# Where the three later steps of a pipelined quantization are issued on VectorE

**Trace summary.** How to read it: one execution, slowest core, us unless ns; L and a number is a source line. 1 busy time by engine, 2 the same in 40 slices (tenths; PEclk the granted TensorE clock), 3 DMA queues, 4 the chain that set the end, 5 groups by cost and what they waited for, 6 DMA issues and landing times. The chain is left out here.

```text
span 7690.8 us, 63486 instructions; the slowest of 8 cores (7624.9 to 7690.8 us)
## 1 busy us (share of the span) xinstructions
PE 5087.0 (66%) x21894; PEld 2428.1 (32%) x21894; DVE 2221.9 (29%) x2790; ACT 1502.4 (20%) x2439; POOL 365.9 (5%) x620
## 2 busy tenths in 40 slices
PE   1666249997888767757777736888888332444467
PEld 1222124443333333324343313434434221111122
DVE  4100450001111132022221045555544566211100
ACT  4555320000000121012222002222222232000000
POOL 0111000001111100000000000000000000000000
PEclk9887569998999878877877867999999555666789
DMA  7999421111111111221111214333331893222245
GB/s 227 294 315 318 148 65 52 54 37 44 42 42 40 54 55 48 81 73 50 50 37 38 81 60 167 130 128 129 130 130 66 233 271 104 65 73 76 77 112 133
DMA packets 665414, 832.70 MB, mean 108 GB/s; under 512 B 434960, under 2 KB 518032, under 8 KB 608144
## 3 DMA queue, kind: packets, MB, share of 16 engines
q1 hardware_dynamic: 468368, 501.45, 21.6%
q0 software_dynamic: 49792, 268.47, 10.1%
q10 hardware_dynamic: 146944, 58.73, 2.8%
HBM read 702.66 MB, written 125.83 MB: 108 GB/s over the span
## 5 line engine op out<-in xcount | busy, mean ns | idle before, releaser
L1262 PE MATMUL PS_SC<-AF 128*128 128x512 bf16 x2048 | 804.5, 393 | 61.4 <-PEq L1192 61.4
L1268 PE MATMUL PS_SC<-AF 128*128 128x512 bf16 x2048 | 803.0, 392 | 0.0
L1623 PE MATMUL PS_SC<-AF 128*128 128x512 bf16 x2048 | 597.0, 453 | 79.2 <-DMA AF<-TOUT 45.7
L901 PE MATMUL PS_C<-AF 128*128 128x512 f32 (+3 forms) x768 | 426.8, 647 | 316.0 <-ACT AF L981 313.4
L650 PE MATMUL PS_D<-AF 128*128 128x512 bf16 x2304 | 538.0, 396 | 136.2 <-ACT AF L670 136.2
L650 PE MATMUL PS_C<-AF 128*128 128x512 bf16 x2304 | 536.2, 395 | 97.2 <-ACT AF L670 66.1
L745 PE MATMUL PS_C<-AF 128*128 128x512 bf16 x1536 | 345.2, 386 | 151.6 <-DVE AF L720 151.6
L179 ACT ACTIVATE AF<-AF 128x2048 f32<-128x2048 f32 x192 | 366.4, 1909 | 271.3 <-DMA AF<-wgv 178.9
L868 PE MATMUL PS_SC<-AF 128*128 128x512 f32 (+1 forms) x640 | 340.3, 672 | 75.8 <-DMA AF<-Qscr 53.3
L650 PEld LDWEIGHTS PS_D<-AF 128*128 128x128 bf16 x2304 | 232.2, 101 | 436.6 <-issue 187.4
L1623 PEld LDWEIGHTS PS_SC<-AF 128*128 128x128 bf16 x2048 | 223.6, 115 | 427.4 <-issue 311.7
(11 more groups left out here) (161 smaller groups left out, 5555.3 us busy)
## 6 DMA issues: line engine op xcount, KB each, us to landing
AF<-wgv POOLq DMA_DIRECT2D x128, 1024.0 KB, 8.7
AF<-wgv SPq DMA_DIRECT2D x128, 1024.0 KB, 4.9
AF<-wout POOLq DMA_DIRECT2D x64, 1024.0 KB, 7.5
AF<-wout SPq DMA_DIRECT2D x64, 1024.0 KB, 7.5
AF<-TOUT SPq DMA_DIRECT2D x512, 128.0 KB, 2.5
AF<-wo SPq DMA_DIRECT2D x128, 256.0 KB, 6.1
HMID<-AF POOLq DMA_DIRECT2D x128, 256.0 KB, 2.7
TOUT<-AF ACTq DMA_DIRECT2D x128, 256.0 KB, 6.2
```

The lines of the kernel that those rows point to most:

```text
L901: te.matmul(self.PS_C.ap()[:, qlo * 128:512], self.af(VB0 + (h % 3) * 2048 + kt * 128, 128), self.af(PTB0 + (kt % 2) * 512 + qlo * 128, 51 ...
L1262: te.matmul(psv, self.bap(2 * AQ1T + c * 1024 + qt * 128, [[1, 128]]), self.bap(2 * (TT0 + mp * 8192) + c * 512, [[1, 512]]), start=(c == ...
L1268: _l = te.matmul(psg, self.bap(2 * AQ1T + c * 1024 + qt * 128, [[1, 128]]), self.bap(2 * (TT0 + mp * 8192 + 4096) + c * 512, [[1, 512]]), ...
L1623: _l = te.matmul(self.PS_SC.ap()[:, qt * 512:(qt + 1) * 512], self.bap(2 * AQ2T + oc * 1024 + (qtg0 + qt) * 128, [[1, 128]]), self.bap(2 * ...
```

**Starting point.**

| | us |
|---|---|
| median of 2 timed runs (7657.95 and 7844.25) | 7751.1 |
| the profiled execution's own time | 7692.36 |
| its span, slowest core (core 3; the others from 7624.9) | 7690.8 |
| TensorE busy, all stages | 5087.0 |
| VectorE busy, all stages | 2221.9 |
| first transpose of the stage p7 (L1609) starts at | 6381.0 |
| last transpose of the stage p7 starts at | 7349.8 |
| matmuls of p7 (L1623), 2048 of them | 597.0 |
| TensorE idle ahead of transposes of p7 until the last rounding operation (L220), 123 times | 568.4 |
| ScalarE idle until transposes of p7, 126 times | 880.2 |

**Task.**

```python
def _act_quant(a):
    scale = QB / jnp.clip(jnp.max(jnp.abs(a), axis=-1, keepdims=True), 1e-05)
    q = jnp.clip(jnp.round(a * scale), -QB, QB) / scale
    return _ste(a, q)
def _bitlinear(x, w):
    return jnp.einsum('bsd,od->bso', _act_quant(x), _weight_quant(w))
...
value, gate = jnp.split(gv, 2, axis=-1)
h = value * jax.nn.silu(gate)          # 8192 wide
h = _bitlinear(h, w_out)               # 8192 -> 2048: the stage p7
return residual + h
```

**Patch.**

`rp_pipe` returns `feed` and `flush`. Before, `feed` for tile k did the first operation of tile k, then the compare of tile k-1, the cast of tile k and the final combine of tile k-1; the waits for the load of tile k and for transpose k-2 stood ahead of the call. Now `feed` first does the final combine of tile k-1, then the two waits (handed in as `pre`), then the first three operations of tile k, each waiting for the one before. The operations, their number and sizes, and all other engines' programs stay as they were.

```diff
-        def s2s3(item):
-            p, src, scale_col, dst_b, m1 = item
+        def s3(item):
+            p, dst_b, m2 = item
+            v.wait_ge(P.sems["VH"], m2)
+            v.scalar_tensor_tensor(
+                P.bap(dst_b, [[1, cols]]),
+                P.af(zoff(p, 1), cols).bitcast(I32), -128.0,
+                P.af(zoff(p, 2), cols), ALU.add,
+                ALU.add).then_inc(P.inc("DV", 1), 1)
+
+        def feed(pre, src, scale_col, dst_b):
+            prev = st["pend"]
+            if prev:
+                s3(prev)
+            p = st["p"]
+            st["p"] ^= 1
+            pre()
+            m0 = P.vmark(v.tensor_scalar(P.af(zoff(p, 0), cols), src, scale_col,
+                                         128.0, ALU.mult, ALU.add))
+            v.wait_ge(P.sems["VH"], m0)
+            m1 = P.vmark(v.tensor_copy(P.af(zoff(p, 1), cols).bitcast(I32),
+                                       P.af(zoff(p, 0), cols)))
             v.wait_ge(P.sems["VH"], m1)
             m2 = P.vmark(v.scalar_tensor_tensor(
                 P.af(zoff(p, 2), cols), P.af(zoff(p, 0), cols), -0.5,
                 P.af(zoff(p, 1), cols).bitcast(I32), ALU.add, ALU.is_gt))
-            return m2
-
-        def feed(src, scale_col, dst_b):
-            p = st["p"]
-            st["p"] ^= 1
-            m0 = P.vmark(v.tensor_scalar(P.af(zoff(p, 0), cols), src, scale_col,
-                                         128.0, ALU.mult, ALU.add))
-            prev = st["pend"]
-            m2p = s2s3(prev) if prev else None
-            v.wait_ge(P.sems["VH"], m0)
-            m1 = P.vmark(v.tensor_copy(P.af(zoff(p, 1), cols).bitcast(I32),
-                                       P.af(zoff(p, 0), cols)))
-            if prev:
-                pp, _, _, pdst, _ = prev
-                v.wait_ge(P.sems["VH"], m2p)
-                v.scalar_tensor_tensor(
-                    P.bap(pdst, [[1, cols]]),
-                    P.af(zoff(pp, 1), cols).bitcast(I32), -128.0,
-                    P.af(zoff(pp, 2), cols), ALU.add,
-                    ALU.add).then_inc(P.inc("DV", 1), 1)
-            st["pend"] = (p, src, scale_col, dst_b, m1)
+            st["pend"] = (p, dst_b, m2)
...
-                            lp = f"L{k % 4}"
-                            v.wait_ge(self.sems[lp], c0[lp] + 16 * (k // 4 + 1))
-                            if k >= 2:
-                                v.wait_ge(self.sems["PE"], PEn[("T", k - 2)])
+                            def pre(k=k):
+                                lp = f"L{k % 4}"
+                                v.wait_ge(self.sems[lp], c0[lp] + 16 * (k // 4 + 1))
+                                if k >= 2:
+                                    v.wait_ge(self.sems["PE"], PEn[("T", k - 2)])
                             hm = self.af(HM2 + (k % 4) * 512, 512)
-                            rp_feed(hm, self.SC2.ap()[:, i:i + 1], 2 * AQN[k % 2])
+                            rp_feed(pre, hm, self.SC2.ap()[:, i:i + 1],
+                                    2 * AQN[k % 2])
```

More of the change, by code:

```diff
@@ L204, in s2s3 @@
                 P.af(zoff(p, 1), cols).bitcast(I32), ALU.add, ALU.is_gt))
-            return m2
-        def feed(src, scale_col, dst_b):
-            p = st["p"]
-            st["p"] ^= 1
-            m0 = P.vmark(v.tensor_scalar(P.af(zoff(p, 0), cols), src, scale_col,
-                                         128.0, ALU.mult, ALU.add))
-            prev = st["pend"]
-            m2p = s2s3(prev) if prev else None
-            v.wait_ge(P.sems["VH"], m0)
-            m1 = P.vmark(v.tensor_copy(P.af(zoff(p, 1), cols).bitcast(I32),
-                                       P.af(zoff(p, 0), cols)))
-            if prev:
-                pp, _, _, pdst, _ = prev
-                v.wait_ge(P.sems["VH"], m2p)
-                v.scalar_tensor_tensor(
-                    P.bap(pdst, [[1, cols]]),
-                    P.af(zoff(pp, 1), cols).bitcast(I32), -128.0,
-                    P.af(zoff(pp, 2), cols), ALU.add,
-                    ALU.add).then_inc(P.inc("DV", 1), 1)
-            st["pend"] = (p, src, scale_col, dst_b, m1)
+            st["pend"] = (p, dst_b, m2)
         def flush():
             prev = st["pend"]
[L229 to L238, removed]
+            if prev is not None:
+                s3(prev)
             st["pend"] = None
```

**Estimate beforehand.** It took block 1 to be bound by exposed load latency and rounding, with TensorE idle before transposes. From about 7690 us, gains of about 350 us (block 1) and 30 us (block 0) gave 7310 us, range 7230 to 7430.

**Effect.** Change in run time: -4.8%.

The changed kernel took 7430.55 us (median of 11 runs, 7290.26 to 7792.29); the kernel before took 7782.68 us beside it (median of 10, 7650.6 to 8145.84). The ratio is 0.9518, 95% interval 0.945 to 0.9585: faster by 4.8%. The profiled execution took 7296.73 us, its span 7295.2 us (before: 7692.36 and 7690.8). In about half of all executions, with every kernel here, the cores of one die, or of both, ran at a lower granted clock; they widen the medians, the ratio leaves them out, and for two of the experiments block times are taken from cores 4 to 7, which were not so affected.

A forecast was written before the change was run, and what follows sets the result against it.

The forecast's parts named there:

- Gain in block 1: Block 1: each tile finishes on its own, earlier-issued load, so 64 periods each lose 5.5 us, about 350 us.
- The work of a group, 5.4 us: Block 1's new period: 16 matmuls at 0.29 us, read from block 2, and a transpose take about 5.4 us.
- The chain, 6.3 us: Block 1: load issue to transpose k stays about 6.3 us, 6.0 plus some 0.3 for four dependent operations, spanning two group ends.
- Gain in block 0: Block 0: waiting for transpose k-2 ends, four dependent operations need about 2.5 us; 64 times 0.45, about 30 us.
- The way to no gain: HMID and TOUT loads share one queue, so idle time moves before loads; dependent operations add 38 us; about 7730 us, little weight.

**Why the prediction was right, and where its sizes were off.**

**The main cause.** In block 1 of the last stage TensorE multiplies the first half of the rows and transposes, between groups of 16 matmuls, the tiles of the second half that VectorE has rounded. Before, VectorE's program had the last operation of tile k behind the wait for the load of tile k+1. SyncE issued that load only when the matmuls ahead of transpose k had ended, so TensorE stood idle for about 6.0 us before nearly every transpose of block 1 (6.3 us on average over the waits within an output strip, eight cores). In one such wait that was 0.5 us to the issue, 3.2 us to VectorE's first operation, 2.3 us of rounding. Moving the last operation ahead of the wait took that chain off; block 1 fell from 793.5 to 438.1 us (means over cores), 355 of the 384 us that the stage lost. The reason holds from two sides. With the waits put back ahead of the last operation and the rest of the change left in, block 1 was 678.0 us. With VectorE left as before and only the loads issued one tile earlier, it was 396.1 us. It is the wait for the load: with only the wait for the transpose put back, block 1 stayed at 430.8 us.

**Gain in block 1**, said to be about 350 us: measured 355 us over the cores, 345.5 us between the two slowest. The mechanism of this step was right; that its size came so close is partly luck, as errors in its parts cancelled.

**Its make-up.** The prediction had a period, from one transpose to the next, fall from 11.5 us to half the sum of a group's work on TensorE (5.4 us) and the chain up to the transpose (6.3 us), 5.9 us. The form is right: the load's issue waits for the end of one group, and the next group runs beside the chain. The mean period, without the ends of the four output strips that the multiplication is cut into, was 5.97 us after the change (eight cores, 5.67 to 6.14). But both terms were mis-sized, in opposite directions.

- *The work of a group, 5.4 us, was somewhat too long.* It was taken from a stretch of block 2 that held one strip end, where TensorE stood idle for about 10 us; without those, 332 matmuls in 90 us are 4.3 us for 16. In block 1 it went with the granted clock: 16 matmuls took 5.30 us where it was 0.68 and 3.62 us where it was 1.00, within a few tiles of each other. The groups that counted in the sum took 4.9 us on average, from 4.3 to 5.3 us by core.
- *The chain, 6.3 us, was too short.* It was 6.9 us on average: 0.5 us from the last matmul to the issue, 3.5 us from there to VectorE's first operation (3.2 us in the sum), and 2.87 us to the transpose, where 2.27 us had been read before and 0.3 us added. The four operations that now wait for each other cost 0.6 us, not 0.3. In three successive tiles the time from the issue to the first operation was 3.3, 4.7 and 4.0 us. The loads of TOUT, the transposed weights, in flight beside it lengthen it by the rows: on the slowest core the load of a tile landed 2.7 us after its issue in block 0, which has none of them, and 3.3 us in block 1 (medians). No run took them away in block 1.

The period of the kernel before was read short as well: 11.5 us was one row, and the mean of the eight cores was 11.89 us. So a period lost 5.9 us and not the 5.5 that the sum multiplied (its own terms give 5.6); but there are 60 such periods and not 64, as the three that hold a strip end (19.6 us before, 19.4 after) and the last one, about 22 us, stayed as they were. 60 times 5.9 is 355 us. Two readings were slightly off besides: the 5.7 us of work count an overlap of transposes and matmuls twice (11.51 less 6.03 is 5.5), and 332 matmuls in 100 us are 0.30 us each, not 0.29.

**The clock** was no term of its own. The sum booked all but 0.3 us of a period's gain as idle time removed, which makes about 19 us of block 1 shorter work and 330 us idle time. In fact 263.6 us were idle time and 81.9 us the same instructions running faster, at a granted clock of 0.82 instead of 0.70 in block 1 (slowest cores). The two errors offset each other. The Trainium skill, page "TensorE: Matmul & The Clock Gate", section "What's actually happening", says that the array is throttled by default to 1.2 of 2.4 GHz and that activity releases it. The traces agree: in block 0, where TensorE is busy 38 of 198 us, the granted clock is 0.50, the level of 1.2 GHz, and in block 2, where it is busy 244 of 319 us, it is 0.92. TensorE's faster work is also most of what earlier loads alone did better than the change in block 1. With them the clock was 0.91: between the slowest cores of the two kernels block 1 differs by 54 us (447.2 and 393.0), and 37 us of that is TensorE's busy time (293.8 and 257.1). Why the clock was higher there was not shown.

**Gain in block 0**, said to be 30 us from 2.97 to about 2.5 us a tile: measured 27.4 us (197.8 to 170.4) and 2.51 us a tile. It belongs to the order of the operations, as it survived when the waits were put back (172.5 us). VectorE had waited for transposes there, 0.95 us a tile and 56.8 us in all; that went away, and longer steps between dependent operations took back 0.5 us of each 0.95.

**The way to no gain** was that idle time before transposes would turn into idle time before loads. It did not happen: in the stage matmuls waited 49.7 us for loads of TOUT after the change and 45.7 us before, and block 1 moved 130 GB/s, as much as block 2's 131 to 132. It begins to happen only one step further on: with earlier loads on top, 86.1 us and 157 GB/s.

**The total.** The forecast was 7310 us, in a range of 7230 to 7430. The profiled execution took 7296.73 us, 13 us below. The measured ratio, 0.9518, is 7320 us on the 7690 that the forecast started from. The median of all eleven runs, 7430.55 us, lies 0.55 us above the upper end of the range, as that of the kernel before, 7782.68 us, lies above the 7690.

**What to carry to other kernels.**

In a software pipeline on an in-order engine, look at what each finished result stands behind in program order, and at when the load it stands behind is issued: a wait for the next tile's data ahead of the last operation of this tile can put a whole load latency on the critical path although the engine is idle most of the time (VectorE worked 149 of 793 us here). The cure can lie at either end, finishing before waiting or issuing the load earlier; here each alone took about half of the block's time off (793.5 us to 438.1 and to 396.1), and the simpler edit of the load order did more in that block. Size a steady period from a stretch without stage ends in it, and count the periods without them.

**What the runs showed of the hardware.**

- A load of 256 KB took 2.9 us from issue to landing (median of the 128 HMID loads of the changed kernel, slowest core): 2.7 us in block 0, where no TOUT loads run, and 3.3 us in block 1, beside four loads of 128 KB for each. The Trainium skill, page "DMA: Bandwidth & Descriptors", section "Anatomy of one DMA — SWDGE (gpsimd) path", fits about 2.0 us fixed plus the bytes at 436 GB/s to transfers issued from GpSimd; by that an estimate for 256 KB is 2.6 us. These loads are issued from SyncE, and the trace has 2.7 and 3.3.
- In a loop in which TensorE waits for something two groups back, the waits can alternate: 3 us and none, though both tiles have the same program. With VectorE's program of before and earlier loads they were even in the rows read, 1.1 to 1.3 us. The idle time before transposes was similar, 124 and 110 us of block 1 (means), but the mean granted clock was 0.77 to 0.89 by core in the first and 0.89 to 0.91 in the second. That the evenness of the waits makes the clock is not shown: of the eight cores of the changed kernel the one with the most transposes that waited (48, core 4) had a granted clock of 0.78, and the one with 47 (core 3) had 0.89.
- The four VectorE operations on 128x512 take nearly the same busy time in either order (0.49, 0.68, 0.42 and 0.69 us before, 0.49, 0.43, 0.69 and 0.69 after). From the start of the first to the transpose it was 2.27 us with independent operations interleaved and 2.86 us with each waiting for the one before it. In the first case an operation started 0.08 us before the end of the one ahead of it, in the second about 0.1 us after it.
